# x arrives a second time, transposed, and is loaded straight into the projections' tile

### Which function is being tuned?

```python
x = L0_attn_x                              # (8, 1024, 256) float32
x = _layernorm(x + attn(x, wq, wk, wv, wo))   # 16 heads of 16, RoPE, causal softmax
x = _layernorm(x + ffn(x, k0, k1, k2, s0, s1, s2))  # 256 -> 1024 -> 1024 -> 256, weights +-1
# in attn:
q = jnp.einsum('bsd,de->bse', x, wq)   # k and v alike
scores = jnp.where(causal, jnp.einsum('hbqd,hbkd->hbqk', rope(q), rope(k)) * scale, -jnp.inf)
o = jnp.einsum('hbqk,hbkd->hbqd', jax.nn.softmax(scores), v)
return jnp.einsum('bsd,de->bse', o, wo)
```

### What does the change do?

The host passes `xt`, x with its last two axes exchanged, as one more input. It is loaded into `x_t` by one transfer of 1 MB a batch. For batch b+1 that transfer stands in the DMA queue behind the second output store and ahead of the gathers of head group 3, and waits for the MLP's last matmul. x itself is loaded into `x_res`, behind the first two gathers of its own batch. The transposes, both copies and `x_in` are gone. The units that held the transposes take row maxima now, so that each unit has fewer of them. At the start `xt` is first in the queue, and `ident` and x stand ahead of `w_o`.

```diff
-OT_UNIT, XT_UNIT = 3, 6
+OT_UNIT, SPLIT_UNIT = 3, 6
...
 MX_AT = (shares(TURN_AT[2] - TURN_LATER + 1 - MX_MLP, (0, 0, 3, 2, 3, 2, 2, 3, 3, 3, 3, 3))
-         + shares(MXB - 2 - TURN_AT[2] + TURN_LATER, (0, 2, 4, 0, 4, 4, 4, 4, 4, 0, 4, 4, 0)) + (0,) * (2 + NU))
+         + shares(MXB - 2 - TURN_AT[2] + TURN_LATER, (0, 2, 4, 4, 4, 4, 4, 4, 4, 0, 4, 4, 4)) + (0,) * (2 + NU))
 MX_AT_FIRST = (shares(TURN_AT[1] + 1 - MX_FIRST, (4, 4, 4, 4, 4, 4, 4))
-               + shares(MXB - 1 - TURN_AT[1] - 1, (4, 4) + (4, 4, 4, 0, 4, 4, 0, 4, 4) + (4, 4, 4, 0, 4, 4, 0))
+               + shares(MXB - 1 - TURN_AT[1] - 1, (4, 4) + (4, 4, 4, 0, 4, 4, 4, 4, 4) + (4, 4, 4, 0, 4, 4, 4))
                + (0,) * (2 + NU))
...
-def build(nc, x, wq, wk, wv, wo, k0, k1, k2, s0, s1, s2, cos, sin, ident, tri, out, scratch):
+def build(nc, x, wq, wk, wv, wo, k0, k1, k2, s0, s1, s2, cos, sin, ident, tri, xt, out, scratch):
     with ExitStack() as ctx:
...
-        x_in = sb("x_in", [P, T, D], F32)
         x_res = sb("x_res", [P, T, D], F32)
...
         x_loaded = sem("x_loaded")
-        x_kept = sem("x_kept")
-        xt_mm, xt_copied = sem("xt_mm"), sem("xt_copied")
+        xt_loaded = sem("xt_loaded")
         v_mm, v_copied = sem("v_mm"), sem("v_copied")
...
-            sp.dma_start(id_sb[:, :], ident).then_inc(id_in, 16)
-            sp.dma_start(x_in[:, :, :], x[0].rearrange("(t p) d -> p t d", p=P)).then_inc(x_loaded, 16)
+            sp.dma_start(x_t, xt[0].rearrange("(c p) n -> p c n", p=P)).then_inc(xt_loaded, 16)
             for c in range(NC):
...
             sp.dma_start(tri_sb[:, :], tri).then_inc(tables_in, 16)
+            sp.dma_start(id_sb[:, :], ident).then_inc(id_in, 16)
+            sp.dma_start(x_res[:, :, :], x[0].rearrange("(t p) d -> p t d", p=P)).then_inc(x_loaded, 16)
             sp.dma_start(w_o[:, :, :], wo.rearrange("(c p) n -> p c n", p=P)).then_inc(w_qkvo_in, 16)
...
-            def load_x(nxt):
-                sp.wait_ge(x_kept, nxt)
+            def load_x(b):
+
+                sp.wait_ge(res_done, b * T)
                 sp.sem_inc(sp_passed, 1)
-                sp.wait_ge(xt_mm, nxt * 2)
+                sp.dma_start(x_res[:, :, :], x[b].rearrange("(t p) d -> p t d", p=P)).then_inc(x_loaded, 16)
+
+            def load_xt(nxt, f):
+
+                sp.wait_ge(qk_mm, nxt * 4)
                 sp.sem_inc(sp_passed, 1)
-                sp.dma_start(x_in[:, :, :], x[nxt].rearrange("(t p) d -> p t d", p=P)).then_inc(x_loaded, 16)
+                if f is not None:
+                    sp.wait_ge(ff_mm, f * 40 + 40)
+                    sp.sem_inc(sp_passed, 1)
+                sp.dma_start(x_t, xt[nxt].rearrange("(c p) n -> p c n", p=P)).then_inc(xt_loaded, 16)
...
                 stack(b, 1)
+                if not first(b):
+                    load_x(b)
                 store_parts(b, 2)
...
                 stack(b, 2)
-                if not last:
-                    load_x(b + 1)
                 max_rows(b, 0)
...
                     store_out(f, 1)
+                if not last:
+                    load_xt(b + 1, f)
                 stack(b, 3)
...
-            def turn_x(b, h):
-
-                if h == 0:
-                    pe.wait_ge(x_loaded, b * 16 + 16)
-                elif first(b):
-                    pe.wait_ge(xt_copied, 1)
-                for c in range(NC):
-                    for t in range(4):
-                        mm = turn(psum[:, 4 + c, t * P:(t + 1) * P], x_in[:, 4 * h + t, c * P:(c + 1) * P])
-                mm.then_inc(xt_mm, 1)
-
             def project_v(b, h):
...
                     pe.wait_ge(v_copied, b * 2 + 1)
-                elif first(b):
-                    pe.wait_ge(xt_copied, 2)
-                else:
+                elif not first(b):
                     pe.wait_ge(exp_done, b * 72 - 1)
...
                     if n == 0:
-                        pe.wait_ge(xt_copied, b * 2 + 2)
+                        pe.wait_ge(xt_loaded, b * 16 + 16)
                         if not first(b):
...
                         ot = u == OT_UNIT and g > 0
-                        xt = u == XT_UNIT and g in (1, 2) and not last
                         if g == G - 1 and u == 0 and not last:
...
                         after_ot = u == OT_UNIT + 1 and 0 < g < G - 1
-                        after_xt = u == XT_UNIT + 1 and g in (1, 2) and not last
-                        places = 2 if after_ot or after_xt else 4
+                        places = 2 if after_ot else 4
                         share = [0] * (4 - places) + [spread(n, i, places) for i in range(places)]
...
                         take(product, 1)
-                        if ot or xt:
+                        if ot:
                             assert n == 0
...
                                 pe.wait_ge(cos_done, (b + 1) * 4 + 1)
-                            if ot:
-                                turn_o(b, g - 1)
-                            else:
-                                turn_x(b + 1, g - 1)
+                            turn_o(b, g - 1)
                         if after_ot:
                             pe.wait_ge(normed, b * 4 + g)
-                        if after_xt:
-                            pe.wait_ge(xt_copied, (b + 1) * 2 + g)
                         take(steps, share[2])
...
-                        if g == G - 2 and u == XT_UNIT + 1:
+                        if g == G - 2 and u == SPLIT_UNIT + 1:
                             take(steps, 1)
...
-            pe.wait_ge(id_in, 16)
-            turn_x(0, 0)
-            turn_x(0, 1)
             pe.wait_ge(w_qkvo_in, 16 * 7)
...
             project_v(0, 1)
+            pe.wait_ge(id_in, 16)
             one(0, None)
...
         def _(act):
-            def copy_xt(b, h):
-                act.wait_ge(xt_mm, b * 2 + h + 1)
-                act.activation(x_t[:, :, h * BANK:(h + 1) * BANK], psum[:, 4:6, :], ACT.Copy).then_inc(xt_copied, 1)
-
             def copy_v(b, h):
...
                         exps(b, g, u, 1)
-                        if u == XT_UNIT and g in (1, 2) and not last:
-                            copy_xt(b + 1, g - 1)
                         if u == NU - 1:
...
-            for h in range(2):
-                copy_xt(0, h)
             act.wait_ge(pool_ready, 1)
...
-            def keep_x(b):
-                pool.wait_ge(x_loaded, b * 16 + 16)
-                if not first(b):
-                    pool.wait_ge(res_done, b * T)
-                pool.sem_inc(pool_passed, 1)
-                pool.tensor_copy(x_res[:, :, :], x_in[:, :, :]).then_inc(x_kept, 1)
-
             def times_sin(b, n):
...
             def one(b, f, last=False):
-                keep_x(b)
                 times_sin(b, 2)
...
                             normalise(b, g - 1)
-                        if g == G - 2 and u == XT_UNIT + 1:
+                        if g == G - 2 and u == SPLIT_UNIT + 1:
                             take(steps, 1)
...
                         if t == 0:
-                            dve.wait_ge(x_kept, b + 1)
+                            dve.wait_ge(x_loaded, b * 16 + 16)
                             if not first(b):
...
         "tri": np.where(col <= row, 0.0, -1.0e38).astype(np.float32),
+        "xt": np.ascontiguousarray(np.asarray(L0_attn_x).transpose(0, 2, 1)),
     }
```

### What does the profiler show before the change?

The page is one execution under the profiler, slowest core; times in us unless marked ns, Lnnn a source line. Parts: engine busy times, 40 slices in busy tenths (PEclk is TensorE's granted clock), DMA queues, the critical chain, the costliest instruction groups (busy, mean ns, idle before and its releaser), DMA issues.

```text
span 2049.6 us, 36362 instructions
## 1 busy us (share of the span) xinstructions
PE 1897.2 (93%) x12320; PEld 927.4 (45%) x12320; DVE 1424.7 (70%) x4350; ACT 854.3 (42%) x996; POOL 371.0 (18%) x366
## 2 busy tenths in 40 slices
PE   5699999998999989999899989999899999999898
PEld 3243555335553445435454344543445435553444
DVE  4785598755987559874798557976589765987244
ACT  1356422662236622465225642256331663226621
POOL 4211220231211211112211122011220221201100
PEclk9599999999999999999999999999999999999999
DMA  5620521205302143023232040320503205302000
GB/s 156 118 32 2 93 61 34 43 17 78 83 12 43 40 56 83 23 32 67 44 72 49 2 87 23 79 43 3 94 32 62 44 2 92 63 12 43 2 0 21
DMA packets 69824, 99.53 MB, mean 49 GB/s; under 512 B 13328, under 2 KB 32528, under 8 KB 69648
## 3 DMA queue, kind: packets, MB, share of 16 engines
q1 hardware_dynamic: 69648, 97.16, 24.6%
HBM read 62.79 MB, written 33.55 MB: 47 GB/s over the span
## 4 chain that ended last, share of the span: by engine, by line
PE 72%; issue 9%; DVE 8%; DMA 4%; ACT 3%; SPq 2%; POOL 1%; DVEq 0%; POOLq 0%; ACTq 0%
PE psum L475 17%; PE psum L524 11%; PE psum L571 11%; PE psum L546 9%; PE psum L464 5%; PE psum L429 5%; PE psum L491 5%; PE psum L382 3%; DMA k_st<-scratch 3%; ACT region L759 2%; PE psum L673 2%; PE psum L406 2%; DVE mx L1022 2%; SPq L325 2%; DVE mx L1018 2%
## 5 line engine op out<-in xcount | busy, mean ns | idle before, releaser
L759 ACT ACTIVATE region<-psum 128x1024 f32<-128x1024 f32 x576 | 560.8, 1024 | 337.7 <-PE psum L546 335.1
L1022 DVE TENSOR_REDUCE mx<-psum 128x1 f32<-128x512 f32 (+2 forms) x1120 | 578.9, 526 | 138.5 <-PE psum L524 127.6
L475 PE MATMUL psum<-region,w 128*128 128x512 f16 x2048 | 519.8, 378 | 0.0
L524 PE MATMUL psum<-k_st,q_st 96*128 96x512 bf16 (+3 forms) x1536 | 449.7, 338 | 58.1 <-DMA k_st<-scratch 33.7
L752 ACT ACTIVATE region<-psum 128x512 f16<-128x512 f32 x256 | 153.1, 598 | 557.0 <-PE psum L475 445.2
L546 PE MATMUL psum<-q_st,k_st 99*128 99x512 bf16 (+3 forms) x1536 | 321.9, 329 | 16.3 <-DMA q_st<-m_parts 8.2
L571 PE MATMUL psum<-region,v_all 128*32 128x256 f32 (+3 forms) x4096 | 335.2, 419 | 0.0
L864 POOL TENSOR_SCALAR_AFFINE_SELECT region<-region 128x512 f32<-128x512 f32 x256 | 168.4, 677 | 831.5 <-ACT region L759 831.5
L524 PEld LDWEIGHTS psum<-k_st,q_st 96*128 96x128 bf16 x1536 | 138.3, 98 | 344.6 <-issue 74.2
L475 PEld LDWEIGHTS psum<-region,w 128*128 128x128 f16 x2048 | 195.1, 97 | 213.4
L1026 DVE CUSTOM_DVE_ANT_0 dump<-psum,tri_sb 128x128 bf16<-128x128 f32 x896 | 235.5, 281 | 0.0
(11 more groups left out here) (80 smaller groups left out, 1330.0 us busy)
## 6 DMA issues: line engine op xcount, KB each, us to landing
scratch<-parts SPq DMA_DIRECT2D x32, 768.0 KB, 4.0
q_st<-scratch SPq DMA_DIRECT2D x192, 128.0 KB, 5.3
k_st<-scratch SPq DMA_DIRECT2D x192, 128.0 KB, 7.6
x_in<-in_x SPq DMA_DIRECT2D x8, 1024.0 KB, 9.9
out<-y SPq DMA_DIRECT2D x16, 512.0 KB, 3.0
q_st<-m_parts SPq DMA_DIRECT2D x96, 8.0 KB, 1.9
region<-in_k SPq DMA_DIRECT2D x1, 1024.0 KB, 10.0
cos_sb<-in_cos SPq DMA_DIRECT2D x1, 512.0 KB, 5.5
```

The costliest lines, as they stand in the source:

```text
L475: mm = pe.matmul(psum[:, q, :], w1[:, c, o * P:(o + 1) * P], a[:, c, :], start=(c == 0 and i == 0), stop=(c == 7 and i == 1), skip_group_c ...
L524: mm = pe.matmul(psum[:, mx_bank(b, e), col:col + end - a], q_st[0:KR, buf, j, t * P:(t + 1) * P], k_st[0:KR, buf, j, a:end], start=True, ...
L759: act.activation(probs[:, U % RING, 2 * h:2 * h + 2, :], psum[:, 2 * h:2 * h + 2, :], ACT.Exp, scale=SCALE).then_inc(exp_done, 1)
L1022: op = dve.tensor_reduce(mx[:, g % 2, j, t, a // BANK:a // BANK + 1], psum[:, bank, col:col + wide], AX.X, ALU.max)
```

### What were the times without the change?

| what | value |
|---|---|
| time, median of 3 | 2052.6 us |
| span of the profiled execution | 2049.6 us |
| TensorE (PE) busy | 1897.2 us, 93% |
| VectorE (DVE) busy | 1424.7 us, 70% |
| ScalarE (ACT) busy | 854.3 us, 42% |
| GpSimd (POOL) busy | 371.0 us, 18% |
| DMA | 99.53 MB, mean 49 GB/s |

### What was predicted before the run?

TensorE, busy 93% of the span, was taken to bound the touched stretches. Seven times (2.05 + 1.0 + 1.5 - 2.4), less 3 us at the start, plus 1.5 us: about 14 us gained, 2039 us, range 2025 to 2051.

### Faster or slower?

Change in run time: +0.39%.

The changed kernel takes 2062.4 us (median of 16 runs, 2057.7 to 2070.0), the kernel before 2055.4 us (16 runs): ratio 1.0039, 95% interval 1.0024 to 1.0054. It is slower by 0.4%. The profiled execution's span is 2061.3 us against 2049.6 us.

The account below looks back on a forecast made before the run.

Parts of the forecast that it names:

- The residual's load stands behind the first gathers of a batch and delays nothing: DMA queue, each batch: the load of x for the residual, queued behind the first gathers, was given no cost.
- Without the copy 1.5 us a batch come back: Without GpSimd's 1.89 us copy, VectorE's four scalings shorten from 2.92 us and TensorE's 1.66 us wait gives back 1.5 us.
- 2.05 us a batch for the transposes: Attention, first seven batches: two blocks of eight transposes leave TensorE's stream, 1.02 us of issue each.
- 1 us for the drained pipeline: Attention: TensorE drained the row-maximum pipeline around each transpose block; removing them gains about 1 us a batch, an estimate.
- 2.4 us for gathers that land later: Head group 3: the new 1 MB load ahead of its gathers lengthens TensorE's wait by some 2.4 us a batch.
- 1.5 us for the copy of the first batch: First batch: a further gain of 1.5 us for its copy, added to the seven-batch sum.
- 3 us lost at the start: Start: w_o, for which the first projection waits, has 1 MB more ahead of it, costing about 3 us.
- The strongest way to the other side: The load slows the gathers' small packets beyond its own transfer, say 6 us a batch; with the start, about 2064 us.

### Why was the prediction wrong?

2039 us with a range of 2025 to 2051 us was predicted, faster by 0.7%; 2062 us was measured, slower by 0.4%.

**The main cause** is a stop of TensorE that the forecast did not have, at each of the five places where the loop over the batches jumps back to its top. TensorE's own instructions come by DMA, and each time it comes back from a jump or from such a stop, a packet of 16 KB on the instruction queue has landed 1.2 to 2.0 us earlier. The change took 32 transposes out of TensorE's stream ahead of the loop, and this moved the places where the stream is cut into blocks: one cut now falls behind the first three matmuls of the loop. It also put the load of 1 MB for the residual at the top of the loop, so that the block behind the cut is fetched while the 16 DMA engines are full. TensorE stops for 2.9 to 4.3 us there, 18.8 us in all, and the clock is at 1.2 GHz for 75 us around the five jumps instead of 48 us. The stretches with a jump grew from 362.0 to 392.1 us. It takes both:

| | residual's load at the loop's top | later in the batch |
|---|---|---|
| stream as changed | 2062.4 us | 2037.8 us |
| 68 idle instructions ahead of the loop | 2035.0 us | 2032.5 us |

Each remedy alone gives back 25 to 27 us, and the two together hardly more. The padding works through the place of the cut and not through the fetch: with it the packet behind the first one of a jump starts 4.0 to 4.8 us after TensorE's return, as late as the 3.1 to 4.8 us of the changed kernel (0.5 to 0.6 us before the change), with the same load running at 318 GB/s beside it, and yet the eight projections run in one piece at all five jumps. The packet behind that one shows that the cut has moved: it starts 20 to 21 us after the return before the change, 7 to 9 us in the changed kernel and 20 to 21 us again with the padding. The Trainium skill has the rule behind this, in "Runtime: NRT & Kernel Launch", section "Instruction fetch mechanics": instructions are refilled in blocks of 16 KiB by a DMA queue of the sequencer's own, and a taken branch to a target outside the window has to wait for a fetch of the target. The trace agrees: at the first jump TensorE is idle for 8.5 to 9.1 us in each of the eight kernels, and at the loop's exit of the changed one not at all.

The steps of the forecast:

- **"The residual's load stands behind the first gathers of a batch and delays nothing": this step failed.** It asked which data wait for that load, and no data do. TensorE's instructions do, and the forecast had no term for the jumps. With the load moved alone the kernel took 2037.8 us, 24.6 us less.
- **"Without the copy 1.5 us a batch come back", of the GpSimd copy of x for the residual: this step failed too, at the five jumps, 7.5 us of the sum.** The shortening is real everywhere: VectorE's four scalings beside the copy take 1.38 us instead of 2.92. But the wait for them had been read at the loop's exit, where TensorE does not stand still for a jump. At a jump in the kernel before, the scalings ended at 736.28 us, TensorE came back at 737.16 us anyway, and it waited for them at none of the five. The gain came at the two turns without a jump, 1.3 and 1.5 us. With the padding, so without the second stops, the five jump stretches took 365.5 us, 3.5 us more than before the change and not 7.5 us less; TensorE's first stops there are 3.2 us longer in sum. The Trainium skill, "SBUF — State Buffer", section "Who interferes with whom", has VectorE and GpSimd share one port pair under an exclusive lock; the trace agrees, as the scalings grew by 1.54 us beside a copy of 1.89 us.
- **2.05 us a batch for the transposes and 1 us for the drained pipeline, less 2.4 us for gathers that land later:** the net of these, 0.65 us a batch, came out at 0.5 us (the six attention stretches became 2.9 us shorter), but by two errors that cancel. With the transposed load moved behind the gathers, and so hardly any delay of theirs left, those stretches were 13.0 us shorter than before, 2.2 us each and not 3.05: the transposes alone account for nearly all of it, and the drained pipeline for little. The load itself cost 10.8 us of the kernel's time by the same run, 1.8 us a batch and not 2.4.
- **1.5 us for the copy of the first batch:** held. A VectorE addition beside it took 2.80 us and takes 1.23 us now.
- **3 us lost at the start:** mis-sized, and lost nowhere. The first projection starts at 15.17 us instead of 13.45, so 1.7 us later, but the first score tile, which waits for the first gathers, starts at 54.02 us instead of 54.88.
- **The first and the last batch:** under-estimated. The time up to the second batch's stores fell by 10.0 us, where the terms added up to under 1 us. TensorE's wait for the first row maxima to land fell from 5.74 to 3.21 us, and its waits for VectorE's reductions behind the second pair of stores of batch 0 from 9.2 to 5.2 us. It fits that no load of x is issued just ahead of those maxima any more and that fewer score tiles stand beside each unit, but no run took these two apart. The last batch fell by 4.1 us, where nothing had been expected; with the padding it fell by 1.0 us only, so a part of this is scatter.
- **The strongest way to the other side** was put down to the gathers' small packets, slowed by the transposed load, at 2064 us. The time came close to it by another way; that load cost 11 us only.

Without the stops the time is inside the forecast range, but not by the way that was forecast: with the padding alone, and both loads where they were, the kernel takes 2035.0 us, 0.9% faster than before. By stretches of the profiled executions, in us against the kernel before, with the terms of the forecast put to the stretches in which they fall:

| stretch | forecast | changed | changed and padded |
|---|---|---|---|
| start to the stores in batch 1 | -0.7 | -10.0 | -12.3 |
| six attention stretches | -3.9 | -2.9 | -4.1 |
| five jumps | -7.5 | +30.1 | +3.5 |
| exit of the loop | -1.5 | -1.5 | -1.5 |
| last batch | 0 | -4.1 | -1.0 |

That the padded kernel falls near the forecast is luck: the first batch gave 12 us more than was put down and the jumps 11 us less.

### What carries over to other kernels?

In a kernel with a loop that all engines run, look at the top of the loop for idle time that ends in "issue", and count instruction fetches among the users of the DMA engines there: keep large loads that nobody needs yet away from it. Before a change is given up because it is slower, put a few idle instructions ahead of the loop and time it again: removing or adding instructions anywhere ahead of a loop moves every cut behind it, and here that was worth 27 us, more than all that the change was made of. And a wait read at one turn of a loop holds for the others only if they look the same: here it was read at the exit, and at the five jumps TensorE was standing still anyway.

### What did the runs show of the hardware that was not expected?

- A jump back left TensorE idle for 7.1 to 9.5 us, at every jump and in every kernel, while gathers filled the DMA engines; the granted clock was at half for 7 to 10 us around it in the kernel before and for 10 to 17 us in the changed one.
- A packet of instructions that started 0.5 to 1.0 us after TensorE's return with no large load beside it started 3.1 to 4.8 us after it beside a load of 1 MB and 4.2 to 4.9 us after it beside 2 MB (stops of 18.8 and 21.0 us over five jumps): the second megabyte added little.
- 68 idle instructions in a stream of thousands moved the time by 1.3%.
- A GpSimd copy of 1.89 us between SBUF tiles stretched VectorE's scalings beside it from 1.36 to 2.92 us, by most of its own length.
